# A two-block decoder kernel: Mamba front per stream with two step projections in a row, the mask bias made in the front, epsilon as a third statistics triple, shorter gates, and new engine orders

### What does this kernel compute?

```python
# six residual layers on x (32, 64, 128), each on layernorm(x), eps 1e-5
x = x + mamba(ln(x))        # below
x = x + xattn0(ln(x), ctx)  # 16 heads of 64, key mask and causal mask
x = x + ffn0(ln(x))         # 8 experts, silu(gate) * up, top 2, gates normalized
x = x + attn1(ln(x))        # rope, 16 heads of 8, causal
x = x + xattn1(ln(x), ctx)  # 16 heads of 8, causal
x = x + ffn1(ln(x))         # 8 experts, relu, top 2

def mamba(x):
    u, x_gate = split(x @ in_proj_w)                  # 2 x 256
    u = silu(conv3(u) + conv_b)                       # depthwise over time
    low, b, c = split(u @ x_proj_w, [256, 272])
    delta = softplus(low @ dt_proj_w + dt_proj_b)
    h = exp(delta * a) * h + delta * b * u            # over time, 256 x 16 states
    y = sum_n(h * c) + u * D_param
    return (y * silu(x_gate)) @ out_proj_w
```

### What was edited?

The input projection and the convolution of each stream run on their own banks, stream 0 first. The product of the weight matrices is gone: a stream's activations are multiplied by x_proj, copied to SBUF, and multiplied by dt_proj; the weights come in two loads instead of one. The mask bias is made of 0 and -1 by one VectorE operation, moved ahead of delta, and scaled by a constant matrix in the matmul that adds it. Epsilon enters the variance as a third triple of the statistics, and the separate addition is gone. The gates are made of a tanh and one fused operation. The reset of the state is a zero column in decay, set once by GpSimd; the per-stream memset of delta is gone. The bf16 copy of the rotation matrix moves from VectorE to GpSimd. The orders of the streams on the engines (TURNS, not all shown) and the places of the extra matmuls are new.

```diff
 PACKS = {
     "w_in": (("w_in", 2 * DI), ("w_conv", NC * 3), ("b_conv", NC)),
-    "steps": (("w_xd", NC * DI), ("w_dt", NC * DI)),
+    "x_proj": (("w_xd", NC * DI),),
+    "dt_proj": (("w_dt", NC * DI),),
...
-            steps += [(name, t, m) for name in ("route", "top2", "lead", "places")]
-        if i == 1:
-            steps.append(("place_row", t, m))
+            steps += [(name, t, m) for name in ("route", "top2", "lead", "places", "picks", "pick_gap")]
         if m == 0 and 1 <= i <= E:
             steps.append(("silu", t, i - 1))
         if i == 1:
-            steps += [(name, t, m) for name in ("gates", "gate_sum")]
+            steps.append(("gates", t, m))
         if 1 <= i <= E and (m == 1 or i == 1):
             steps.append(("act", t, m, i - 1))
-        if i == 1:
-            steps += [(name, t, m) for name in ("gate_first", "gate_second", "gate_rows", "gate_done")]
...
-        if t == 0 and s == STEPS // 2:
-            steps += [("masks", t), ("causal", t), ("turns", t)]
     return steps
 
 
 def layer_norm(t, l):
-    return [(name, t, l) for name in ("stats", "spread_of", "eps", "norm")]
+    return [(name, t, l) for name in ("stats", "spread_of", "norm")]
 
 
 def attention(t, k):
@@ -191,8 +185,8 @@
 
     steps = []
     if t == 1:
-        steps += [(name, t, j) for name in ("keys0", "values_c", "context") for j in range(2)]
-    steps += [(name, t) for name in ("steps", "bc_high", "bc_rest", "skip", "bc_next", "bc_low", "rates", "delta", "du", "far")]
+        steps += [("turn_ctx", t)] + [(name, t, j) for name in ("keys0", "values_c", "context") for j in range(2)]
+    steps += [(name, t) for name in ("x_proj", "bc_high", "steps", "bc_rest", "skip", "bc_next", "bc_low", "rates", "masks", "delta", "du")]
...
 WARM = {
-    ("gate_y", 0): 2,
-    ("probs", 0, 0, 0): 2,
+    ("norm", 0, 2): 6,
+    ("probs", 0, 0, 0): 5,
     ("project1", 0): 2,
-    ("spread", 0, 1): 2,
-    ("up", 0, 0, 0): 2,
+    ("spread", 0, 1): 5,
+    ("turn_out", 0, 2): 1,
     ("up", 0, 1, 0): 2,
     ("context", 1, 0): 1,
-    ("gate_y", 1): 5,
-    ("norm", 1, 4): 1,
-    ("project1", 1): 2,
+    ("norm", 1, 3): 1,
+    ("norm", 1, 5): 1,
+    ("probs", 1, 0, 0): 1,
     ("up", 1, 0, 0): 2,
-    ("up", 1, 1, 0): 2,
-    ("values0", 1, 0): 1,
     ("values1", 1, 1, 0): 1,
     ("values1", 1, 2, 0): 1,
...
             load("w_in")
+            load("x_proj")
             load("mamba")
-            load("steps")
+            load("dt_proj")
+            sp.dma_start(mask_in[:], a["mask"].partition_broadcast(P)).then_inc(mask_loaded, 16)
             sp.dma_start(ctx_in[:], a["ctx"]).then_inc(ctx_loaded, 16)
...
-                        ins = mm(ps[:, 2 + m, cols(t)], w_in[:, m * P:(m + 1) * P], xT[:, cols(t)])
-                        if t == STREAMS - 1:
-                            ins.then_inc(inproj_done, 1)
+                        mm(bank(raw_bank(t, m), P), w_in[:, m * P:(m + 1) * P], xT[:, cols(t)]).then_inc(inproj_done, 1)
                 for m in range(NC):
                     ins = mm(ps[:, 6, m * T:(m + 1) * T], w_in[:, (NC + m) * P:(NC + m + 1) * P], xT[:])
                 ins.then_inc(inproj_done, 1)
 
-            def turn_ctx():
+            def turn_ctx(t):
                 pe.wait_ge(ctx_loaded, 16)
-                for t in range(STREAMS):
-                    ins = pe.transpose(ps[:, 4, t * P:(t + 1) * P], ctx_in[:, t, :], ident)
+                pe.wait_ge(conv_done, 2 * NC)
+                for i in range(STREAMS):
+                    ins = pe.transpose(ps[:, 4, i * P:(i + 1) * P], ctx_in[:, i, :], ident)
                 ins.then_inc(inproj_done, 1)
 
-            def fuse_steps():
-                pe.wait_ge(loaded["steps"], 16)
+            def step_bias(t):
+                for m in range(NC):
+                    mm(bank(BANKS * t)[:, m * P:(m + 1) * P], b_dt[:, m * P:(m + 1) * P], ones_row, m == 0, False)
+
+            def x_proj(t):
+
+                if t == 0:
+                    pe.wait_ge(loaded["x_proj"], 16)
+                else:
+                    pe.wait_ge(soft_step[0], 1)
+                pe.wait_ge(u_ready, NC * (t + 1))
                 for m in range(NC):
                     for c in range(NC):
-                        ins = mm(ps[:, 7, m * DI:(m + 1) * DI], w_xd[:, c, m * P:(m + 1) * P], w_dt[:, c, :], c == 0, c == NC - 1)
-                ins.then_inc(inproj_done, 1)
-
-            def step_bias(t):
-                for m in range(NC):
-                    mm(ps[:, (0, 7)[t], m * P:(m + 1) * P], b_dt[:, m * P:(m + 1) * P], ones_row, m == 0, False)
-
-            def step_rates(t):
+                        ins = mm(bank(7)[:, m * P:(m + 1) * P], w_xd[:, c, m * P:(m + 1) * P], u_act[:, c, cols(t)], c == 0, c == NC - 1)
+                if t == 0:
+                    ins.then_inc(dt_done[t], 1)
+                    pe.wait_ge(loaded["mamba"], 16)
+                for c in range(NC):
+                    ins = mm(bc_psum(t), w_xbc[:, c, :], u_act[:, c, cols(t)], c == 0, c == NC - 1)
+                ins.then_inc(dt_done[t], 1)
+
+            def steps_of(t):
+
+                if t == 0:
+                    pe.wait_ge(loaded["dt_proj"], 16)
+                else:
+                    pe.wait_ge(kx_lin[t], 1)
+                    step_bias(t)
+                pe.wait_ge(soft_step[t], 1)
                 for m in range(NC):
                     for c in range(NC):
-                        ins = mm(ps[:, (0, 7)[t], m * P:(m + 1) * P], w_step[:, c, m * P:(m + 1) * P], u_act[:, c, cols(t)], False,
-                                 m == NC - 1 and c == NC - 1)
-                return ins
-
-            def step_inputs(t):
-                bc = ps[0:96, 2, 0:P] if t == 0 else ps[0:96, 7, 2 * P:3 * P]
-                for c in range(NC):
-                    ins = mm(bc, w_xbc[:, c, :], u_act[:, c, cols(t)], c == 0, c == NC - 1)
-                return ins
-
-            def steps_of(t):
-
-                if t == 0:
-                    pe.wait_ge(loaded["mamba"], 16)
-                    pe.wait_ge(u_ready, NC)
-                    step_inputs(t).then_inc(bc_done, 1)
-                    pe.wait_ge(wstep_ready, 1)
-                    step_rates(t).then_inc(z_done[t], 1)
-                    turn_ctx()
-                else:
-                    step_bias(t)
-                    step_rates(t)
-                    step_inputs(t).then_inc(z_done[t], 1)
+                        ins = mm(bank(BANKS * t)[:, m * P:(m + 1) * P], w_dt[:, c, m * P:(m + 1) * P], dt_low[:, c, cols(t)], False, m == NC - 1 and c == NC - 1)
+                ins.then_inc(z_done[t], 1)
...
-                mm(at(t, j), ident16[:], bias0[:, cols(t)].unsqueeze(1).to_broadcast([P, HP // 2, P]), stop=False)
+                pe.wait_ge(setup, MASKS_SET)
+                mm(at(t, j), far16[:], bias0[:, cols(t)].unsqueeze(1).to_broadcast([P, HP // 2, P]), stop=False)
...
-                        ins = act.activation(decay[:, s % RING, i, c, :], delta[:, c, cols(t)], ACT.Exp, scale=a_neg[:, c, n:n + 1])
+                        ins = act.activation(later(decay[:, s % RING, i, c, :]), later(delta[:, c, cols(t)]), ACT.Exp, scale=a_neg[:, c, n:n + 1])
                 ins.then_inc(decay_ready[t], 1)
                 if t == 1 and s == STEPS - 1:
                     act.preload_act_table_set("exp_and_others")
 
+            def x_proj(t):
+                if t == 1:
+                    act.wait_ge(dt_done[t], 1)
+                    act.copy(dt_low[:, :, cols(t)], bank(7, NC * P).rearrange("p (c t) -> p c t", c=NC)).then_inc(soft_step[t], 1)
+
             def steps_of(t):
                 act.wait_ge(z_done[t], 1)
                 e = dt_e[:, :, cols(t)]
-                act.activation(e, ps[:, (0, 7)[t], 0:NC * P].rearrange("p (c t) -> p c t", c=NC), ACT.Abs).then_inc(soft_step[t], 1)
-                act.wait_ge(soft_step[t], 1)
+                act.activation(e, at(t, 0, NC * P).rearrange("p (c t) -> p c t", c=NC), ACT.Abs).then_inc(soft_step[t], 1)
+                act.wait_ge(soft_step[t], 2)
                 act.activation(e, e, ACT.Exp, scale=-1.0).then_inc(soft_step[t], 1)
-                act.wait_ge(soft_step[t], 2)
+                act.wait_ge(soft_step[t], 3)
                 act.activation(e, e, ACT.Ln, bias=1.0).then_inc(soft_step[t], 1)
-                if t == 0:
-                    act.wait_ge(inproj_done, 5)
-                    act.copy(ctxT[:], ps[:, 4, 0:T]).then_inc(ctxT_ready, 1)
+
+            def turn_ctx(t):
+                act.wait_ge(inproj_done, 6)
+                act.copy(ctxT[:], ps[:, 4, 0:T]).then_inc(ctxT_ready, 1)
...
-                act.activation(top_e[:, t:t + 1], top_e[:, t:t + 1], ACT.Exp).then_inc(tope_ready[t], 1)
+                act.activation(share[:, t:t + 1], lead_by[:, t:t + 1], ACT.Tanh, scale=0.5).then_inc(share_ready[t], 1)
+                act.wait_ge(share_ready[t], 2 * m + 1)
```

(171 more changed lines are left out.)

55 lines of the change are left out of this document (22 added, 33 removed), and 17 rows, old and new, of the table TURNS.

### What did one profiled run look like?

One profiled execution on the slowest core, in us unless ns is written; L12 is line 12 of the kernel. 1 busy time (PEld: TensorE's weight loads), 2 busy tenths in 40 slices (PEclk: granted clock), 3 DMA queues, 4 the chain that ended last, 5 costly groups with the idle time before them and its releaser, 6 DMA issues.

```text
span 165.5 us, 3614 instructions; the slowest of 8 cores (162.3 to 165.5 us)
## 1 busy us (share of the span) xinstructions
PE 149.6 (90%) x1382; PEld 117.8 (71%) x1382; DVE 118.8 (72%) x339; ACT 74.8 (45%) x202; POOL 38.5 (23%) x57
## 2 busy tenths in 40 slices
PE   6987696998797899999999999996999999899993
PEld 2666464875385675989977689684778788698993
DVE  2268949897999998749966886886766763655581
ACT  3274976817885970424251161261037135162400
POOL 6200353760696575200203001003000200100000
PEclk9999969999999999999999999999699999999999
DMA  4799999996000000000000000000000000000001
GB/s 99 212 316 335 330 355 343 357 330 240 0 4 0 4 2 0 0 4 0 6 0 4 0 0 4 0 2 0 0 6 0 4 0 4 0 0 0 0 0 36
DMA packets 2195, 12.40 MB, mean 75 GB/s; under 512 B 377, under 2 KB 1026, under 8 KB 1666
## 3 DMA queue, kind: packets, MB, share of 16 engines
q1 hardware_dynamic: 2032, 12.14, 22.7%
q10 hardware_dynamic: 146, 0.03, 0.1%
HBM read 12.04 MB, written 0.13 MB: 74 GB/s over the span
## 4 chain that ended last, share of the span: by engine, by line
PE 45%; issue 24%; DVE 14%; POOL 6%; DMA 4%; ACT 4%; SPq 1%; POOLq 0%; DVEq 0%
PE ps L507 42%; DVE swept L1105 6%; DMA pack_front<-in_steps 4%; POOL swept L999 4%; PE ps L693 2%; DVE ps L1094 1%; ACT scores L906 1%; POOL rstd L976 1%; DVE xn L1074 1%; PE ps L521 1%; DVE row_sum L1197 1%; ACT decay L867 1%; DVE row_max L1188 1%; DVE scores L1264 1%; DVE scores L1209 1%
## 5 line engine op out<-in xcount | busy, mean ns | idle before, releaser
L507 PE MATMUL ps<-xT,pack_moe 128*128 128x128 f32 x256 | 34.3, 279 | 0.0
L507 PEld LDWEIGHTS ps<-xT,pack_moe 128*128 128x128 f32 x256 | 30.9, 192 | 3.1 <-issue 2.6
L999 POOL TENSOR_TENSOR swept<-swept,c_copy 128x512 f32<-128x512 f32 x14 | 17.7, 1269 | 21.7 <-DVE swept L1105 20.8
L867 ACT ACTIVATE decay<-late,pack_mamba 128x128 f32<-128x128 f32 x64 | 20.3, 394 | 5.1 <-DVE late L1153 5.1
L976 POOL TENSOR_TENSOR rstd<-var_eps,half 128x1 f32<-128x1 f32 x12 | 6.6, 549 | 63.4 <-DVE var_eps L1070 63.4
L1105 DVE TENSOR_TENSOR_SCAN swept<-decay,ps 128x512 f32<-128x512 f32 x16 | 19.4, 1214 | 0.6
L507 PE MATMUL ps<-swept,ident 128*128 128x256 f32 x54 | 16.4, 423 | 3.4 <-POOL swept L999 2.1
L1371 DVE SCALAR_TENSOR_TENSOR x_res<-ps,gate,x_res 128x128 f32<-128x128 f32 x32 | 11.0, 346 | 9.8 <-PE ps L507 9.5
L507 PEld LDWEIGHTS ps<-swept,ident 128*128 128x128 f32 x54 | 9.6, 200 | 8.8 <-POOL swept L999 4.6
L507 PE MATMUL ps<-warm 128*128 128x512 bf16 x40 | 14.2, 454 | 1.2 <-DVE warm L1383 1.2
L845 ACT COPY xT<-ps 128x128 f32<-128x128 f32 x12 | 3.2, 264 | 26.3 <-PE ps L521 26.3
(11 more groups left out here) (164 smaller groups left out, 260.8 us busy)
## 6 DMA issues: line engine op xcount, KB each, us to landing
pack_moe<-in_moe SPq DMA_DIRECT2D x1, 4120.0 KB, 34.5
pack_moe<-in_moe SPq DMA_DIRECT2D x1, 3076.0 KB, 22.5
pack_attn<-in_attn SPq DMA_DIRECT2D x1, 1088.0 KB, 12.3
pack_keys<-in_keys SPq DMA_DIRECT2D x1, 1024.0 KB, 9.9
pack_attn<-in_attn SPq DMA_DIRECT2D x1, 514.0 KB, 23.2
pack_front<-in_steps SPq DMA_DIRECT2D x1, 512.0 KB, 7.4
pack_attnx<-in_attnx SPq DMA_DIRECT2D x1, 385.0 KB, 13.1
pack_shape<-in_shape SPq DMA_DIRECT2D x1, 326.0 KB, 10.2
```

Source lines behind the costliest of these rows:

```text
L507: return pe.matmul(out_ap, lhsT, rhs, start=start, stop=stop)
L867: ins = act.activation(decay[:, s % RING, i, c, :], delta[:, c, cols(t)], ACT.Exp, scale=a_neg[:, c, n:n + 1])
L999: pool.tensor_tensor(weighed[:, s % RING], state[:, s % RING], c_rows, ALU.mult).then_inc(hc_done[t], 1)
```

### What were the times without the change?

| | |
|---|---|
| time, median of 3 runs | 167.24 us (166.39 to 168.47) |
| profiled execution, its own time | 167.26 us |
| its span, slowest core | 165.5 us (all cores 162.3 to 165.5) |
| PE busy | 149.6 us (90%), 1382 matmuls |
| PE weight load busy | 117.8 us (71%) |
| DVE busy | 118.8 us (72%), 339 instructions |
| ACT busy | 74.8 us (45%) |
| POOL busy | 38.5 us (23%) |
| HBM read | 12.04 MB, DMA engines busy in the first 41 us |

### Did it help?

Change in run time: -2.9%.

The changed kernel takes 162.1 us (median of 4 runs, 161.73 to 162.27), the kernel before 167.06 beside it (4 runs, 166.39 to 168.47): a ratio of 0.9713, 95% interval 0.9676 to 0.975. By the ratio that is 4.8 us less, about twice the forecast 2.5. Ratios and counts of cores leave out executions that ran clearly slower than the rest (one of the kernel before took 181.42 us, with one die at a clock of 0.81 to 0.90).

The account below looks back on a forecast made before the run. Bound by a serial chain up to the scan, then by two streams filling the engines, TensorE full in late layers. Front 1.3, epsilon 0.6, gates and bias 0.3, orders 0.3 off 167.2 gave 164.7 us, range 161.6 to 168.0.

Parts of the forecast that it names:

- the front: Serial chain before the scan: unfused step projections, stream 0 first, end 1.5 us earlier near 12.1, counted as 1.3 at the end.
- spread with a mean of zero: Granted clock on the cores: adds spread only, a moved dip being worth 2 to 3 us either way.
- the chain behind the projection: Softplus chain after the second step projection, before the first decay: said to be as long as before.
- the 0.2 taken off for the way to the end: From projection to kernel end: 1.5 us earlier counted as only 1.3, since both scans stand in the chain.
- Epsilon 0.6: Epsilon steps, six per stream, about 0.2 us each with hand-over; those in full TensorE stretches hidden, 0.6 in all.
- gates and bias 0.3: Shorter gates and moved bias relieve VectorE by some 2 us, mostly off the chain: 0.3 us.
- orders 0.3: New order of the streams on the engines: must realise the other gains, its own worth guessed at 0.3 us.
- The way to 171 us: Slowest core's clock falls again through new order or fewer extra matmuls, plus stalls between streams: 171 us; slower given 0.06.

### Why the forecast had the direction right and the size half

The forecast was 164.7 us, 2.5 less; measured were 162.1. The main cause of the 4.8 us (by the ratio) is an earlier start of the scan, and the second is a clock that stays up. A core with the full clock throughout takes 159.9 us now and took 163.0 (medians of 32 and 53 core spans), 3.1 less, and 2.4 of that is an earlier first decay, the first step of the scan. And the time is that of the slowest of eight cores: its span lay 2.1 us above such an undisturbed core before (165.1 against 163.0) and lies 0.5 above it now (160.4 against 159.9), 1.6 less. The two make 4.7. More than half of the 1.6 is the fall of TensorE's clock, which no core shows any longer: two extra matmuls that removed most falls from the kernel before took 0.9 us off its slowest core and 1.0 off the time. The rest was not tested by itself; it goes with loads that arrive more evenly. Core spans of the full clock lay between 161.8 and 164.1 us before, lie between 159.3 and 160.5 now, and lay between 161.7 and 162.8 when only the mask's small load was moved in the kernel before. Against the forecast the spread of the cores is the largest miss, 1.6 where nothing was counted; the front brought 2.4 instead of 1.3, and all else 0.6 instead of 1.2.

- *The clock was taken as spread with a mean of zero.* This is the step that failed. The forecast read 0.979 and 165.5 us on one core and 1.000 and 162.3 on another, and said that a moved dip is worth 2 to 3 us either way. But with the fall already in the time of before, and a change that rewrites the list of extra matmuls, the view of all cores and the stretches by two microseconds would have shown one fixed place: five of eight cores falling to the half clock between 112 and 116 us, around a wait of TensorE for a layer norm (0.97 us on the worst core, with TensorE busy 0.72 of 2 us). The new list has an extra matmul on each side of that wait. Two such matmuls added to the kernel before, and nothing else, brought the core spans with a low clock from 115 of 168 down to 7 of 80; with the old list put into the changed kernel there were 73 of 80, and the time went back to 166.65 us. In the changed kernel the list does it only together with the new orders: with the old orders and the new list 39 of 80 spans had a low clock, and why is open. The price of a fall there is 1.1 to 1.3 us on most cores of the kernel before, 2.3 on the worst. One of its cores also fell near 20 us, for 1.5 us; such early falls are gone as well, and no run tested what removed them. The levels agree with the Trainium skill, page "TensorE: Matmul & The Clock Gate", section "What's actually happening": the gate knows two levels, 1.2 and 2.4 GHz, and its watching is not aligned with the start of the kernel. The trace agrees on the levels: 1.00 ahead of the fall and 0.50 in the three stretches behind it on the worst core. Of two cores with the same work up to 114 us one fell and one did not, which fits the second point; the trace does not show the watching itself.

- *The front would bring 1.5 us at the projection and 1.3 at the end.* The end of the step projections was forecast at 12.1 and came at 12.0 on core 0, from 13.6, so the size of that step was right there. The whole term was mis-sized, 1.3 where 2.36 was measured, since three things were not seen. The row it used, a product of the weights that starts at 9.63, is the second earliest of eight cores: the median was 10.05, as the weights came late, and over the eight cores the first softplus step moved by 1.8 (medians 14.02 and 12.20). Moving the mask's small broadcast load behind them, alone, brought the first decay 0.8 us forward and the time 1.2 us down. The forecast called the chain behind the projection as long as before; but the reset by memset had kept decay waiting for delta, its product with u and the memset, so that it started 1.05 us after delta did, and starts 0.50 after it now: nearly 0.6. And the 0.2 taken off for the way to the end was wrong, as the 2.36 us at the first decay arrive in full. The unfused projection, which the forecast took, with the convolution per stream, for the whole of it, is worth 0.5 us in the profiled executions and 1.0 in the time: with the product restored the kernel took 163.06.

- *Epsilon 0.6, gates and bias 0.3, orders 0.3.* Together 1.2 were counted outside the front and 0.56 measured there (0.42 in the scans, 0.14 in the late layers), with a part of epsilon in the front besides. The 100 us from the last scan to the last weighted sum of an expert changed by 0.14: where TensorE is full, shorter chains on VectorE give nothing. That TensorE is full there was in the forecast, and the count did not follow it far enough.

- *Orders as a small extra.* For the late layers the size was right and the part they play was not: they are a condition. With the old orders and the new list of extra matmuls the time was 167.9, with the new orders and the old list 166.65, both about the time of before. On cores of the full clock the part behind the last scan takes 101.78 and 102.31 us so, but 100.32 with both new and 100.56 with both old. A list that fits its order stands inside waits; moved behind one, five extra matmuls take 1.24 us of an engine that has work.

- *The way to 171 us*, a further fall of the clock, did not come: the clock went the other way. Its mechanism is the one that the wrong combinations of orders and list then showed, with more falls and work behind extra matmuls, at 166.65 and 167.9 us.

Not settled: how the remaining 0.5 us of the front divide between epsilon, convolution per stream and the order of the loads, how much of the scans' 0.42 is the gates' or the orders', and what keeps the early falls away.

### What carries over to other kernels?

Where the time is that of the slowest core, look at the spread of cores and at the granted clock in short stretches before pricing anything: a fixed place where some cores fall is a cost that can be removed, and a change of fillers (extra matmuls) or of the order near it can outweigh the work it saves: here a wrong pairing cost 4.5 to 5.8 us and two fillers won 1.0. Fillers belong to an order; whoever moves steps has to place them anew, inside the waits. On a path that starts with loads, price the steps by the median core, not by the one core of the page, and ask which small load shares the engines with the one that is awaited.

### What did the runs show of the hardware?

- The clock fell at a short wait: on the worst core TensorE was idle for 0.97 us, busy 0.72 of the 2 us around it and 1.95 of the 2 before them, and the clock then stood at 0.50 for over 6 us although the engine was busy nearly all the time. Another core did the same work (0.73 of 2 us) and kept 1.00. With the old list in the changed kernel five cores were busy only 0.36 to 0.49 of the 2 us from 14 us and kept 1.00 too, so the busy time of one such stretch does not tell whether the clock falls.
- A broadcast of 32 KB to 128 partitions on a second queue (146 packets on that queue, 2 without it) held up the weights: 512 KB of them landed 7.8 us after their issue with it and 6.6 with the broadcast behind them on their own queue, and the product that needs them started at 10.05 and at 9.25 (medians). The Trainium skill, page "DMA: Bandwidth & Descriptors", section "Queues, rings and completion order", says that a DMA engine takes turns between its queues packet by packet; the delay agrees with that, though the trace does not show the turns themselves.
- Parts of the program that wait for no transfer repeat within 0.05 us from core to core and from run to run (in the kernel before and its two variants 43.79 to 43.83 us from first decay to last scan, 100.44 to 100.49 from there to the last sum, on cores of the full clock). A difference of 0.1 us in such a distance is a difference of the program, while whole times of the kernel before vary by 2 us.
